# Split halves of context and normalised rows made by the earlier phases and kept in DRAM, instead of split again in every head group

## What was changed

The linear attention stores both halves of its context to DRAM (ctx_halves). The ternary feed-forward splits its transposed rows: ScalarE makes two copies from PSUM, the rounded one and a raw one, GpSimd subtracts, and SyncE stores both halves (xn_halves) once the low half is there. The softmax attention loads halves straight into the tiles that TensorE reads; copies, subtractions and raw tiles go. As the loads now write what TensorE reads, they are issued later in the turn, when TensorE has read the tile for the last time.

```diff
...
 B_LOOP_END = 10
-LATE = 4 * (2 * 1024 + 2 * 2048 + 4096 + 7168 + 2048)
+LATE = 4 * (2 * 1024 + 2 * 2048 + 4096 + 7168 + 2048 + 1024)
 LN_EPS, RMS_EPS, Q_EPS = 1e-5, 1e-6, 1e-5
...
+    ctx_stored = t.sem("ctx_stored")
+    HELD["ctx_halves"] = ctx_halves = nc.dram_tensor("ctx_halves", (2, B, P, KC, S), F32, kind="Internal").ap()
     weights = [(d["WkT"], wk), (d["WqT"], wq), (d["WvT"], wv), (d["WoT"], wo)]
...
                     sp.dma_start(x_ln[:, :, :], x_b[b + 1]).then_inc(loaded["x"], 16)
+                if front:
                     sp.wait_ge(done["ctx"], b + 1)
+                    for z in range(2):
+                        sp.dma_start(ctx_halves[z, b], f32(ctxT[z][:, :, :])).then_inc(ctx_stored, 16)
+                if prep:
                     sp.dma_start(ctx_raw[:, :, :], d["ctxT"][b + 1]).then_inc(loaded["ctx"], 16)
...
                 sp.wait_ge(tw.stored, 16 * TWC)
+            sp.wait_ge(ctx_stored, 32 * B)
             sp.wait_ge(stored, 16 * B)
...
                     act.wait_ge(full["v"], b)
+                    act.wait_ge(ctx_stored, 32 * b)
                 act.copy(ctxT[0][:, :, :], ctx_raw[:, :, :]).then_inc(hi["ctx"], 1)
...
         yn = t.sb("yn", [P, D])
-        y, ynT = t.sb("y", [P, D]), t.sb("ynT", [P, KC, P])
+        y, ynT_raw, ynT = t.sb("y", [P, D]), t.sb("ynT_raw", [P, KC, P]), t.pair("ynT", [P, KC, P])
+        HELD["xn_halves"] = xn_halves = nc.dram_tensor("xn_halves", (2, NT, P, KC, P), F32, kind="Internal").ap()
...
     res_ready = t.sem("res_ready")
+    ynT_lo = t.sem("ynT_lo") if not biased else None
     stored, storedT = t.sem("stored"), t.sem("storedT")
...
             if late:
-                sp.wait_ge(done["ynT"], n - 1)
-                sp.dma_start(d["xnT"][n - 2], ynT[:, :, :]).then_inc(storedT, 16)
+                sp.wait_ge(ynT_lo, n - 1)
+                for z in range(2):
+                    sp.dma_start(xn_halves[z, n - 2], f32(ynT[z][:, :, :])).then_inc(storedT, 16)
             if mid:
...
             if tiles_T:
-                sp.wait_ge(storedT, 16 * tiles_T)
+                sp.wait_ge(storedT, 32 * tiles_T)
         return load_first_x, load_gate, load_rest, lambda: run(sp, tile), tile, stores_done
...
                 if k > 2:
-                    act.wait_ge(storedT, 16 * (n - 2))
+                    act.wait_ge(storedT, 32 * (n - 2))
                 act.wait_ge(full["ynT"], n - 1)
-                act.copy(flat(ynT), y_T).then_inc(done["ynT"], 1)
+                act.copy(flat(ynT[0]), y_T)
+                act.copy(flat(ynT_raw), y_T).then_inc(done["ynT"], 1)
             if front:
...
                 rstd_of(lny, y_moments, y_var, y_rstd, n)
+            if late:
+                pool.wait_ge(done["ynT"], n - 1)
+                pool.tensor_tensor(flat(ynT[1]), flat(ynT_raw), f32(flat(ynT[0])), ALU.subtract).then_inc(ynT_lo, 1)
         return constants, first_tiles, lambda: run(pool, tile), tile
...
     t = Tensors(nc, stack, "c")
...
     oT = t.pair("oT", [P, HG, S])
+    t.sb("last_of_b", [P, 1024])
     raw_wq, raw_wkv, raw_wo = t.sb("raw_wq", [P, KC, HG * HD1]), t.sb("raw_wkv", [P, 2, KC, 2 * HD1]), t.sb("raw_wo", [P, HG, D])
     wq, wkv, wkv_ctx = t.pair("wq", [P, KC, HG * HD1]), t.pair("wkv", [P, KC, 2 * HD1]), t.pair("wkv_ctx", [P, KC, 2 * HD1])
-    raw_xn, raw_ctx = t.sb("raw_xn", [P, KC, TB, P]), t.sb("raw_ctx", [P, KC, S])
     xnT, ctxT = t.pair("xnT", [P, KC, S]), t.pair("ctxT", [P, KC, S])
...
     full = t.sems("full", "q qT kv kv_ctx keysT s pT o wo")
-    hi = t.sems("hi", "qT keysT v pT oT xn ctx w")
-    done = t.sems("done", "q_raw q qT kv kv_ctx keysT s pT o wo xn ctx")
+    hi = t.sems("hi", "qT keysT v pT oT w")
+    done = t.sems("done", "q_raw q qT kv kv_ctx keysT s pT o wo")
     w_lo = t.sem("w_lo")
...
     dst_b = dst.rearrange("(b t p) n -> b p t n", p=P, t=TB)
-    xnT_b = d["xnT"].rearrange("(b t) p k s -> b t p k s", t=TB)
+    ctx_halves = HELD.pop("ctx_halves")
+    xn_halves = HELD.pop("xn_halves").rearrange("z (b t) p k s -> z b t p k s", t=TB)
...
-    def xn_lo_half(eng, i):
-
-        c = slice(i * KC // 2, (i + 1) * KC // 2)
-        eng.tensor_tensor(xnT[1][:, c, :].rearrange("p a b -> p (a b)"), raw_xn[:, c, :, :].rearrange("p a b c -> p (a b c)"),
-                          f32(xnT[0][:, c, :]).rearrange("p a b -> p (a b)"), ALU.subtract).then_inc(done["xn"], 1)
-
     def programs(ffn_b, ffn):
...
                 def load_xn(b):
-                    for tt in range(TB):
-                        sp.dma_start(raw_xn[:, :, tt, :], xnT_b[b, tt]).then_inc(loaded["xn"], 16)
+                    for z in range(2):
+                        for tt in range(TB):
+                            sp.dma_start(f32(xnT[z][:, :, tt * P:tt * P + P]), xn_halves[z, b, tt]).then_inc(loaded["xn"], 16)
+                def load_ctx(b):
+                    for z in range(2):
+                        sp.dma_start(f32(ctxT[z][:, :, :]), ctx_halves[z, b]).then_inc(loaded["ctx"], 16)
...
                 load_xn(0)
-                sp.dma_start(raw_ctx[:, :, :], d["ctxT"][0]).then_inc(loaded["ctx"], 16)
+                load_ctx(0)
                 b_tile(11, 11)
...
                 b_tile(15, 15)
-                sp.wait_ge(done["xn"], 2)
+                b_tile(16, 16)
+                b_tile(17, 17)
+                sp.wait_ge(full["kv_ctx"], 1)
+                load_ctx(1)
+                sp.wait_ge(full["q"], 2)
                 load_xn(1)
-                b_tile(16, 16)
-                sp.wait_ge(done["ctx"], 1)
-                sp.dma_start(raw_ctx[:, :, :], d["ctxT"][1]).then_inc(loaded["ctx"], 16)
-                b_tile(17, 17)
                 def turn(g, b, n, pos, odd):
-                    if pos not in ("pen", "last"):
-                        nxt = b + 2 if pos not in ("pre", "end") else b + 2 - B
-                        sp.wait_ge(done["xn"], 2 * n + 4)
-                        load_xn(nxt)
-                        sp.wait_ge(done["ctx"], n + 2)
-                        sp.dma_start(raw_ctx[:, :, :], d["ctxT"][nxt]).then_inc(loaded["ctx"], 16)
                     if pos == "first":
...
                         load_rest()
+                    if pos not in ("pen", "last"):
+                        nxt = b + 2 if pos not in ("pre", "end") else b + 2 - B
+                        sp.wait_ge(full["kv_ctx"], n + 2)
+                        load_ctx(nxt)
+                        sp.wait_ge(full["q"], 2 * n + 4)
+                        load_xn(nxt)
                 turns(sp, turn)
...
                 pe.wait_ge(ffn_b.done["up"], 2 * NT)
-                pe.wait_ge(done["xn"], 2)
+                pe.wait_ge(loaded["xn"], 64)
                 pe.wait_ge(w_lo, 1)
...
                 b_front(NT, NT)
-                pe.wait_ge(done["ctx"], 1)
+                pe.wait_ge(loaded["ctx"], 32)
                 pe.wait_ge(w_lo, 2)
...
                     if front:
-                        pe.wait_ge(done["xn"], 2 * n + 4)
+                        pe.wait_ge(loaded["xn"], 64 * n + 128)
                         if pos == "end":
...
                         keys_values(kv_ps[0], xnT, wkv, "kv")
-                        pe.wait_ge(done["ctx"], n + 2)
+                        pe.wait_ge(loaded["ctx"], 32 * n + 64)
                         if pos == "end":
...
                         act.copy(flat(wo[0]), flat(raw_wo)).then_inc(hi["w"], 1)
-
-                def xn_hi(m):
-                    act.wait_ge(loaded["xn"], 32 * (m + 1))
-                    act.copy(flat(xnT[0]), raw_xn[:, :, :, :].rearrange("p a b c -> p (a b c)")).then_inc(hi["xn"], 1)
-
-                def ctx_hi(m):
-                    act.wait_ge(loaded["ctx"], 16 * (m + 1))
-                    act.copy(flat(ctxT[0]), flat(raw_ctx)).then_inc(hi["ctx"], 1)
...
                 b_tile(12, 12, between=lambda: (weights_hi("wkv", 1), weights_hi("wkv_ctx", 1)))
-                b_tile(13, 13, between=lambda: xn_hi(0))
-                b_tile(14, 14, between=lambda: ctx_hi(0))
+                b_tile(13, 13)
+                b_tile(14, 14)
                 b_tile(15, 15)
...
                     square_q(0, tt)
-                ctx_hi(1)
-                xn_hi(1)
                 keysT_hi(0)
...
                     probsT_hi(1, n)
-                    if prep:
-                        ctx_hi(n + 2)
                     if front:
...
                         copy_q(n + 1, 1)
-                    if prep:
-                        xn_hi(n + 2)
                     if front:
...
                         act.wait_ge(ffn_b.stored, 16 * NT)
-                        act.wait_ge(ffn_b.storedT, 16 * NT)
+                        act.wait_ge(ffn_b.storedT, 32 * NT)
                     oT_hi(0, n)
...
                 pool.memset(k_eps, HD1 * RMS_EPS).then_inc(init_done, 1)
-                def xn_lo(m):
-                    pool.wait_ge(hi["xn"], m + 1)
-                    xn_lo_half(pool, 0)
-
-                def ctx_lo(m):
```

(21 more changed lines are left out.)

## The computation

```python
x = x + _L0_xattn_ref(_layernorm(x), ctx_2048, ctx_2048, mask, L0 weights...)
x = x + _L0_ffn_ref(_layernorm(x), L0_ffn_w_gate, L0_ffn_w_up, L0_ffn_w_down)
x = x + _L1_xattn_ref(_layernorm(x), ctx_2048, L1 weights...)
x = x + _L1_ffn_ref(_layernorm(x), L1 weights...)

def _L1_xattn_ref(x, h_ctx_kv, wq, wk, wv, wo, wk_ctx, wv_ctx, q_norm_w, k_norm_w):
    q, k, v = x @ wq, x @ wk, x @ wv                  # 16 query heads, 4 key heads, 128 wide
    k_ctx, v_ctx = h_ctx_kv @ wk_ctx, h_ctx_kv @ wv_ctx
    # rms_norm of q, k, k_ctx; rotary on q and k; keys = [k_ctx, k], causal on k
    probs = softmax(q @ keys.T / sqrt(128) + mask)
    return (probs @ values) @ wo
```

## Where the time went without the edit

| | |
|---|---|
| time, median of 3 | 1786.92 us (1786.41 to 1789.39) |
| profiled execution, its own time | 1784.73 us |
| its span | 1783.0 us |
| PE busy | 1674.3 us, 94% |
| DVE busy | 1306.1 us, 73% |
| ACT busy | 1044.2 us, 59% |
| POOL busy | 837.2 us, 47% |
| DMA | 203.55 MB, mean 114 GB/s |

### One profiled run, no edit

How to read it: one execution, slowest core, us unless ns; L and a number is a source line. 1 busy time by engine, 2 the same in 40 slices (tenths; PEclk the granted TensorE clock), 3 DMA queues, 4 the chain that set the end, 5 groups by cost and what they waited for, 6 DMA issues and landing times.

```text
span 1783.0 us, 29844 instructions
## 1 busy us (share of the span) xinstructions
PE 1674.3 (94%) x9988; PEld 1354.3 (76%) x9988; DVE 1306.1 (73%) x2803; ACT 1044.2 (59%) x2094; POOL 837.2 (47%) x872
## 2 busy tenths in 40 slices
PE   7999999589888999999999999999999999888987
PEld 6999999345446888888889888898888888634443
DVE  4343765189886777797877878787887878689995
ACT  4654554066666656575666656566675656556664
POOL 1111111145456636456463645636455453268786
PEclk9999999699998999999999999999999999999999
DMA  8754666423343231213212123121314121321121
GB/s 289 282 229 176 240 239 254 186 76 105 131 134 129 82 95 48 94 48 133 81 50 92 48 85 131 57 86 47 95 49 154 60 67 51 145 78 54 59 65 42
DMA packets 94073, 203.55 MB, mean 114 GB/s; under 512 B 8336, under 2 KB 42128, under 8 KB 89616
## 3 DMA queue, kind: packets, MB, share of 16 engines
q1 hardware_dynamic: 93968, 202.22, 32.2%
HBM read 157.23 MB, written 44.96 MB: 113 GB/s over the span
## 4 chain that ended last, share of the span: by engine, by line
PE 50%; DVE 9%; POOL 5%; issue 4%; ACT 1%; DVEq 0%; POOLq 0%
PE c_A L65 16%; PE c_D L65 8%; PE c_C L65 5%; PE c_B L65 5%; POOL d_h L979 3%; PE c_B L1366 3%; PE c_C L1366 2%; PE c_C L1357 2%; PE c_D L1357 2%; PE c_A L1357 2%; PE c_B L1357 1%; PE d_ps L830 1%; DVE d_up L1048 1%; DVE d_h_max L1062 1%; PE c_C L1347 1%
## 5 line engine op out<-in xcount | busy, mean ns | idle before, releaser
L1534 ACT ACTIVATE c_probs<-c_probs,c_n_bias,c_q_scale 128x384 f32<-128x384 f32 (+1 forms) x256 | 192.5, 753 | 173.2 <-DVE c_n_bias L1807 171.5
L1679 POOL TENSOR_TENSOR c_k_sse<-c_k_ss,c_consts 128x2 f32<-128x2 f32 x64 | 12.6, 197 | 441.5 <-DVE c_k_ss L1762 441.4
L1818 DVE TENSOR_SCALAR c_probs<-c_probs,c_p_inv 128x384 f32<-128x384 f32 (+1 forms) x256 | 104.7, 452 | 4.6
L65 PE MATMUL c_D<-c_wq_hi,c_xnT_hi 128*128 128x512 f32 x256 | 105.7, 413 | 0.0
L65 PE MATMUL c_D<-c_wq_hi,c_xnT_lo 128*128 128x512 f32 x256 | 100.4, 392 | 0.0
L65 PE MATMUL c_D<-c_wq_lo,c_xnT_hi 128*128 128x512 f32 x256 | 99.8, 390 | 0.0
L1758 DVE TENSOR_TENSOR c_oT_lo<-c_A,c_oT_hi 128x512 fp32r<-128x512 f32 x64 | 44.2, 691 | 73.1 <-ACT c_oT_hi L1548 73.0
L65 PE MATMUL c_A<-c_probsT_hi,c_v_hi 128*128 128x512 f32 x224 | 89.0, 397 | 0.3 <-DVE c_probsT_lo L1758 0.3
L65 PE MATMUL c_A<-c_probsT_hi,c_v_lo 128*128 128x512 f32 x224 | 88.6, 395 | 0.0
L65 PE MATMUL c_A<-c_probsT_lo,c_v_hi 128*128 128x512 f32 x224 | 88.5, 395 | 0.0
L1667 POOL TENSOR_TENSOR c_q_rows<-c_q_a,c_q_b 128x512 f32<-128x512 f32 x64 | 83.0, 1297 | 6.9 <-POOL c_q_b L1663 3.8
(11 more groups left out here) (300 smaller groups left out, 5917.5 us busy)
## 6 DMA issues: line engine op xcount, KB each, us to landing
a_ffn_raw<-in_ffn_w SPq DMA_DIRECT2D x8, 3072.0 KB, 17.1
a_ffn_raw<-in_ffn_w SPq DMA_DIRECT2D x8, 2496.0 KB, 10.7
c_raw_xn<-xnT SPq DMA_DIRECT2D x64, 256.0 KB, 3.4
c_raw_ctx<-in_ctxT SPq DMA_DIRECT2D x32, 512.0 KB, 4.9
c_x_res<-xw SPq DMA_DIRECT2D x32, 512.0 KB, 3.7
xw<-c_y SPq DMA_DIRECT2D x32, 512.0 KB, 3.1
ffn_ternary<-a_ffn_out SPq DMA_DIRECT2D x4, 1536.0 KB, 14.7
ffn_ternary<-a_ffn_out SPq DMA_DIRECT2D x4, 1248.0 KB, 8.7
```

Of the source, the lines that this page charges most:

```text
L65: mm = pe.matmul(out, a, b, start=(k == 0), stop=(k == n - 1))
L1534: ins = act.activation(probs[:, u, j, 0:kb * P], probs[:, u, j, 0:kb * P], ACT.Exp, bias=n_bias[:, u, j:j + 1], scale=q_scale[:, u // 2, h ...
L1818: ins = dve.tensor_scalar(row, row, p_inv[:, u, j:j + 1], None, ALU.mult)
```

## On the chip

Run time went up by 4.5%.

The changed kernel takes 1865.74 us (1864.57 to 1870.71) against 1786.66 us for the kernel before in the same comparison: a ratio of 1.0447, 95% interval 1.0423 to 1.0471. It is 79 us slower. The forecast was 1837 us with a range up to 1850; the direction held, the size did not.

A forecast was written before the change was run, and what follows sets the result against it. TensorE was taken to bound the softmax attention, with the cost in the ternary feed-forward's DMA queue order. 1786.9 + 50 (feed-forward) - 2 (head-group changes) + 2 (first turn) = 1837 us, range 1816 to 1850.

The forecast's parts named there:

- That step: Ternary feed-forward: x_ln load queues behind the store awaiting GpSimd's subtraction, making a 14.9 us loop instead of 10.36.
- The rival: Ternary feed-forward: GpSimd subtracts sooner, load in time, only group-change relief counts, 1783 us; chances 0.03 faster, 0.04 same.
- The feed-forward: Ternary feed-forward: x_ln loads of 11 tiles stand in the loop at 4.6 us a tile, costing 50 us.
- The term set to nothing: Linear attention: the extra stores of its context halves cost nothing.
- The term that was too small: First turn of the softmax attention: loads of batch 1 stand behind the last halves and may cost 2 us.
- The gain in the turns: Softmax attention: taking the splits away beside changes of head group gives back 2 us over three such changes.
- the argument: Softmax attention: removing splits unloads ScalarE, GpSimd and VectorE, for which TensorE hardly waits, so the gain is only 2 us.

## Looking back

### Why the prediction was right in its mechanism and too low in its sum

**The main cause: one DMA queue, and a store in it that waits for the last operation of a tile.** The prediction said that the store of the transposed rows would now wait for GpSimd's subtraction, that the next tile's x_ln load stands behind that store in SyncE's program order, and that this makes a loop of 14.9 us a tile in place of 10.4. That step was right, and the phase grew by 59 of the 81 us. In seven regular intervals between the reads of x_ln by VectorE the tile took 15.1 to 15.6 us in the changed kernel, 10.4 to 10.5 in the kernel before. The rival, that GpSimd would reach the subtraction sooner, did not come: in the tile whose x_ln was read at 407.85 it began 8.43 us later, right behind y_rstd. What the loop is longer than forecast lies in two of its terms: from the end of the subtraction to the issue of x_ln it took 2.66 us where 2.2 were estimated, and the load took 3.24 us in place of 3.0. With the subtraction moved to the gap where GpSimd stood idle, and all added work kept, the kernel took 1818.8 us in place of 1865.7: 47 of the 79 us hang on the place of one operation of 1.27 us. The other way round, the kernel before with nothing added but a wait of its store for the small operation in front of that place took 1823.5 us in place of 1787.4.

**What failed: three terms of the sum.** The prediction added up 50 us for the feed-forward, 2 for the start of the softmax attention, nothing for the linear attention, and took off 2 for the turns. The traces show 59, 10, 9 and 0.5 us on top, and 1.6 in the last phase, 81 us in all. The misses of 9, 8 and 9 us in the first three put the time above the range.

**The feed-forward: the last four tiles were counted like the others.** The prediction took 11 tiles at 4.6 us, 50 us. The seven regular intervals cost 34 us (107.8 less 73.6), 4.9 each. The last four took 17.8, 22.0, 20.7 and 18.0 us in place of 12.4, 13.3, 14.6 and 12.5, which is 26 us or 6.4 each. There the queue also issues weights, constants and the first halves for the next phase between the residual and x_ln, as it did before. In one of these tiles of the changed kernel the first store of halves was issued at 528.06 and x_ln at 533.95, 5.9 us later, and x_ln took 6.3 us to land among the others; in a regular tile it is issued 2.5 us behind the first store (417.73 to 420.21). All of this now stands inside the loop, and the first halves are six transfers where there were three. The loop by itself does much of it: in the kernel before with only the late wait added, the last four tiles rose by 3.9 us each and the regular ones by 3.0. The first four intervals are a little shorter than before (40.6 against 41.2 us), so the phase as a whole lost 59 us against the 50 of the sum.

**The term set to nothing: the stores of the linear attention, 9 us.** The prediction gave no reason for the nothing. ScalarE works on the feed-forward weights there between its other operations and waits for their loads in program order. With 8.4 MB of stores in the same queue, issued ahead of those loads, such a wait grew in three batches, from 4.37 to 7.40, 4.97 to 7.94 and 2.85 to 6.62 us, and what stands behind it on ScalarE comes late, down to TensorE. The timeline of ScalarE in the changed kernel shows the second:

```profile
256.60 3.44 ACT L162 ACTIVATE a_ffn_raw<-a_ffn_raw,a_magic,a_ffn_inv 128x1664 f32<-128x1664 f32 x2 [7.94 <-DMA a_ffn_raw<-in_ffn_w]
259.95 1.54 ACT L490 ACTIVATE a_qT<-a_ps,a_bqk 128x256 f32<-128x256 f32 x4
261.37 1.02 ACT L496 CAST a_oT_hi<-a_ps 128x1024 fp32r<-128x1024 f32 x1
```

a_oT_hi is what VectorE turns into a_oT_lo, and TensorE waited 12.1 us for a_oT_lo in all, against 2.9 before. The stores alone, put into the kernel before, made it 13 us slower. Whether the queue order or the traffic makes the loads late was not tried.

**The term that was too small: the start of the softmax attention, 10 us in place of 2.** The prediction named the cause, loads of batch 1 behind the last halves, but not its size. TensorE stood 6.42 us for them at the first turn:

```profile
638.85 1.72 SPq L1254 DMA_DIRECT2D c_xnT_lo<-xn_halves  x2
...
646.57 0.55 PE L65 MATMUL c_A<-c_wkv_hi,c_xnT_hi 128*128 128x256 f32 x1 [6.42 <-DMA c_xnT_lo<-xn_halves]
```

and then ran slowly for a while, since the wait had cost it its clock. In these windows of the changed kernel (busy time of PE, PEld, DVE, ACT, POOL, then granted clock, DMA share, GB/s) the granted clock, third from the end, tells it:

```profile
640.00:646.50 6.50, 0.16 (x1) 0.00 (x0) 4.68 (x19) 3.63 (x10) 0.00 (x0) 0.85 1.11 345
646.50:651.20 4.70, 4.63 (x22) 4.66 (x23) 0.00 (x0) 0.00 (x0) 0.00 (x0) 0.50 1.04 422
652.00:656.00 4.00, 4.00 (x36) 4.00 (x35) 3.62 (x12) 3.36 (x9) 1.20 (x2) 1.00 0.55 196
```

A granted clock of 0.50 is the lower of the two levels, 1.2 GHz; the 24 products of the keys took 5.1 us (646.57 to 651.65) where they had taken 2.9 us at full clock before (569.04 to 571.92). So 2.2 us come on top of the wait, 8.6 of the 10. The Trainium skill, "TensorE: Matmul & The Clock Gate", Part 1, has the throttled state as the default, and activity as what releases it; these windows agree. With the same loads issued ahead of the last tile of the feed-forward (and the subtraction early in both) the stretch from the last read of x_ln to the first c_y fell from 91.0 to 82.3 us, against 82.7 before the change.

**The gain in the turns came, and one late load took it back.** The 31 turns took 963.0 us before and 963.5 after, but 30 of them fell together from 932.0 to 928.6 us, most of it (2.6 us) around the second change of head group: 3.4 us where the prediction gave 2. VectorE, ScalarE and GpSimd lost 82, 46 and 105 us of busy time in the whole kernel for it, so the argument held that most of the relief lies off the path of TensorE, which sets the turn. One turn grew from 30.98 to 34.95 us, a cost that the prediction did not have. SyncE issues there a weight and a bias of the last phase, 2 MB and 1 MB, and behind them the halves that TensorE reads next:

```profile
1411.65 0.37 SPq L761 DMA_DIRECT2D d_w_gate<-ffn_ternary  x1
...
1414.97 6.80 SPq L1254 DMA_DIRECT2D c_xnT_lo<-xn_halves  x2
```

The halves took 7 to 12 us to land, where those of the rows took 4 to 6 one turn before, and TensorE stood for them:

```profile
1428.10 0.36 PE L65 MATMUL c_A<-c_wkv_hi,c_xnT_hi 128*128 128x256 f32 x1 [2.33 <-DMA c_xnT_lo<-xn_halves]
```

The granted clock was 0.71 over the 5.9 us behind the wait; 0.29 of these is 1.7 us, the rest of the 4.0. The kernel before issues the same two transfers ahead of its raw rows, but these had landed at 1352.0 and TensorE read their halves only from 1381.7 on. The long turn stands in all three kernels that load halves (34.95, 34.95 and 34.99 us) and in none of the three that load raw rows (30.98, 30.98 and 30.95). No run moved these weights, so that they are what made the halves late is read from the order in the queue and not shown.

Beside these, the last phase is 1.6 us longer; no cause was looked for.

### What to carry to other kernels

Before adding a wait to a transfer, read on in the program order of its queue to the next transfer that feeds the tile's first operation: if what the wait is for stands late in the tile, the whole tile becomes one serial loop, and its length is the sum along it, whatever the busy shares say. Give the producer of a store the earliest idle place on its engine, and issue what the next phase reads first ahead of the last stores of the phase before. A load that writes the very tile that the bound engine reads has lost its slack: look for large transfers ahead of it in the queue (2.33 us of wait here, in a turn that had none before). Work taken from engines for which the bound engine hardly waits buys little, here 3.4 us of 963, so its price in added DMA and in added waits has to be close to nothing too.

### What the runs showed of the hardware

In the turns before the change, two small operations of VectorE, 128x128 each, took 2.82 us together, while GpSimd ran its subtraction of the context and the operation behind it:

```profile
920.85 2.38 POOL L1649 TENSOR_TENSOR c_ctxT_lo<-c_raw_ctx,c_ctxT_hi 128x1024 fp32r<-128x1024 f32 x1
921.75 2.82 DVE L1781 TENSOR_SCALAR c_k_rows<-c_k_a,c_k_rms 128x128 f32<-128x128 f32 x2
923.19 1.29 POOL L1661 TENSOR_TENSOR c_q_a<-c_q_raw,c_q_cos 128x512 f32<-128x512 f32 x1
```

The first of the two took 1.57 us and ended at 923.32, 0.09 us after the subtraction; the second took 1.33 us and ended at 924.57, 0.09 us after c_q_a. So their length follows the operations of GpSimd and not their own size. With the subtraction gone, and 54 of the 64 operations beside nothing of GpSimd, the median is 0.28 us in place of 1.34, and their busy time falls from 84.4 to 17.6 us. The Trainium skill, "GPSIMD Engine Reference", Specifications, says that GpSimd shares its SBUF interfaces with VectorE and contends with VectorE's operations in a two-port mode or with two SBUF inputs. The trace agrees as to the contention and shows its size, a factor of five on a small operation; in which mode the operation ran it does not show. It also shows that such a relief can be worth little: about 1 us off each of 64 operations, and with all that went from the three engines the turns gave back 3.4 us.
